# Cross attention: four small tail products replaced by one over a block-diagonal tile

### What does this kernel compute?

```python
NL, D, H, DFF = (6, 128, 16, 512)
HD = D // H
def _attn(q, k, v, mask):
    scores = jnp.einsum('bqhd,bkhd->bhqk', q, k) / np.float32(np.sqrt(HD))
    scores = jnp.where(mask[:, None, None, :], jnp.float32(-jnp.inf), scores)
    w = jax.nn.softmax(scores, axis=-1)
    return jnp.einsum('bhqk,bkhd->bqhd', w, v)
for i in range(NL):
    ...
    q = _rope((xn @ cq_w[i].T).reshape(B, L, H, HD))
    k = _rope((context @ ck_w[i].T).reshape(B, LC, H, HD))
    v = (context @ cv_w[i].T).reshape(B, LC, H, HD)
    a = _attn(q, k, v, ctx_mask).reshape(B, L, D) @ co_w[i].T
    x = x + a
```

### Which lines change?

The tails' value tile `cv1` becomes block-diagonal, 128 rows by 128 columns for each group of four heads: rows 32j to 32j+31 hold the values of head j in columns 32j to 32j+7 and a one in column 32j+8, and zeros elsewhere. One product over all 128 rows and 128 columns takes the place of four of 32 rows and 9 columns; it writes all of `o_ps`. The zeros and the ones are set once at the start by GpSimd; VectorE's copies (L1321) write the same number of elements at other places.

```diff
-        cv1 = sb("cv1", [P, HG, HD + 1])
+        cv1 = sb("cv1", [P, HG, P])
...
-        CONSTANTS = 5
+        CONSTANTS = 9
...
-            nc.gpsimd.memset(cv1[:, :, :], 1.0).then_inc(setup_done, 1)
+            nc.gpsimd.memset(cv1[:, :, :], 0.0).then_inc(setup_done, 1)
             nc.gpsimd.memset(minus_half[:, :], -0.5).then_inc(setup_done, 1)
-            pool.wait_ge(setup_done, CONSTANTS)
+            pool.wait_ge(setup_done, CONSTANTS - 4)
+            for j in range(4):
+                nc.gpsimd.memset(cv1[32 * j:32 * j + 32, :, 32 * j + HD:32 * j + HD + 1], 1.0).then_inc(setup_done, 1)
+                pool.wait_ge(setup_done, CONSTANTS - 3 + j)
...
-                    for j in range(4):
-                        r = slice(32 * j, 32 * j + 32)
-                        last = mm(o_ps[32 * j:32 * j + HD + 1, :], cv1[r, g, :], probs[(5 * g + 4) % PROBS][r, :],
-                                  start=False, stop=True, skip_group_check=True)
+                    last = mm(o_ps[:, :], cv1[:, g, :], probs[(5 * g + 4) % PROBS][:, :], start=False, stop=True,
+                              skip_group_check=True)
                 last.then_inc(pv_done, 1)
...
                     last = nc.vector.tensor_copy(
-                        cv1[r, :, 0:HD], l_ps[r, D:2 * D].rearrange("p (g j d) -> p g j d", g=HG, j=4)[:, :, j, :])
+                        cv1[r, :, 32 * j:32 * j + HD], l_ps[r, D:2 * D].rearrange("p (g j d) -> p g j d", g=HG, j=4)[:, :, j, :])
```

### What did one profiled run look like?

One profiled execution on the slowest core, in us unless ns is written; L12 is line 12 of the kernel. 1 busy time (PEld: TensorE's weight loads), 2 busy tenths in 40 slices (PEclk: granted clock), 3 DMA queues, 4 the chain that ended last, 5 costly groups with the idle time before them and its releaser, 6 DMA issues. The chain is left out here.

```text
span 3014.5 us, 56295 instructions
## 1 busy us (share of the span) xinstructions
PE 2659.2 (88%) x15462; PEld 1198.6 (40%) x15463; DVE 2061.6 (68%) x5179; ACT 1652.2 (55%) x2918; POOL 676.9 (22%) x903
## 2 busy tenths in 40 slices
PE   5658847899999999999999999999999999996698
PEld 3435521234334343343433434334343343332276
DVE  7762346577777877778777787777877778753345
ACT  4642201456666666666566665666656666664244
POOL 4532221122221212212122121221212212111000
PEclk9878955899999999999999999999999999998789
DMA  0003121121222212222122221222212122111000
GB/s 34 1 15 123 61 83 43 43 61 45 72 65 57 75 40 72 62 60 70 45 72 57 65 68 47 72 56 66 64 50 72 52 70 59 50 30 29 11 11 25
DMA packets 82611, 162.13 MB, mean 54 GB/s; under 512 B 28374, under 2 KB 69170, under 8 KB 76754
## 3 DMA queue, kind: packets, MB, share of 16 engines
q1 hardware_dynamic: 81298, 156.49, 18.7%
q0 software_dynamic: 1024, 2.10, 0.2%
HBM read 119.95 MB, written 36.25 MB: 52 GB/s over the span
## 5 line engine op out<-in xcount | busy, mean ns | idle before, releaser
L1241 ACT ACTIVATE tf_probs<-tf_s_ps 128x512 f32<-128x512 f32 x2016 | 1120.8, 596 | 640.0 <-PE tf_s_ps L1152 428.8
L1328 DVE TENSOR_REDUCE tf_neg_maxM<-tf_m_ps 128x1 f32<-128x512 f32 x1536 | 981.7, 682 | 242.0 <-PE tf_m_ps L1124 236.0
L1152 PE MATMUL tf_s_ps<-tf_q_hat,tf_k_hat 76*128 76x512 bf16 x1536 | 552.8, 392 | 52.0 <-ACT tf_probs L1241 39.6
L1124 PE MATMUL tf_m_ps<-tf_k_hat,tf_q_hat 73*128 73x512 bf16 x1536 | 526.1, 396 | 71.1 <-issue 33.1
L1178 PE MATMUL tf_o_ps<-tf_probs,tf_v_aug 128*9 128x512 f32 x3072 | 404.4, 605 | 1.7 <-ACT tf_probs L1241 0.5
L1336 DVE TENSOR_REDUCE tf_neg_maxC<-tf_m_ps 128x3 f32<-128x480 f32 (+2 forms) x552 | 307.5, 611 | 61.6 <-PE tf_m_ps L1135 59.4
L1152 PEld LDWEIGHTS tf_s_ps<-tf_q_hat,tf_k_hat 76*128 76x128 bf16 x1536 | 144.5, 98 | 417.5 <-ACT tf_probs L1241 331.2
L1124 PEld LDWEIGHTS tf_m_ps<-tf_k_hat,tf_q_hat 73*128 73x128 bf16 x1536 | 144.6, 99 | 381.1 <-DVE tf_neg_maxM L1328 199.3
L1253 ACT ACTIVATE tf_o_sb<-tf_o_ps 128x512 f32<-128x512 f32 x192 | 114.6, 597 | 168.3 <-PE tf_o_ps L1188 147.2
L883 POOL TENSOR_TENSOR tf_roped<-tf_own,tf_partner 128x512 f32<-128x512 f32 (+1 forms) x96 | 103.8, 1081 | 419.6 <-DVE tf_partner L1311 419.0
L1135 PE MATMUL tf_m_ps<-tf_ck_hat,tf_cq_hat 73*128 73x160 bf16 x1536 | 173.2, 238 | 19.8 <-DVE tf_neg_maxC L1336 13.6
(11 more groups left out here) (349 smaller groups left out, 3530.6 us busy)
## 6 DMA issues: line engine op xcount, KB each, us to landing
tf_q_hat<-tf_q_rows SPq DMA_DIRECT2D x24, 1152.0 KB
tf_k_hat<-tf_k_rows SPq DMA_DIRECT2D x72, 384.0 KB
tf_cq_hat<-tf_cq_rows SPq DMA_DIRECT2D x24, 1152.0 KB
tf_q_rows<-tf_parts_q SPq DMA_DIRECT2D x24, 384.0 KB, 2.5
tf_k_rows<-tf_parts_k SPq DMA_DIRECT2D x24, 384.0 KB, 2.5
tf_cq_rows<-tf_parts_cq SPq DMA_DIRECT2D x24, 384.0 KB, 2.5
tf_ck_hat<-tf_ck_rows SPq DMA_DIRECT2D x72, 120.0 KB
moe_w_in<-in_m_in_dram SPq DMA_DIRECT2D x8, 512.0 KB, 6.9
```

The costliest lines, as they stand in the source:

```text
L1124: mm(m_banks[st.bank_of("M", piece)][:, :], q_hat[b][0:ROWS_MAX, head, q * P:(q + 1) * P], k_hat[b][0:ROWS_MAX, head, :], start=True, stop ...
L1152: last = mm(out[:, :], k_hat[b][0:ROWS_ALL, head, kt * P:(kt + 1) * P], q_hat[b][0:ROWS_ALL, head, :], start=True, stop=True)
L1241: nc.scalar.activation(probs[c % PROBS][:, :], s_banks[st.bank_of("S", piece)][:, :], ACT.Exp)\
L1328: nc.vector.tensor_reduce(neg_max["M"][:, piece[2]:piece[2] + 1], m_banks[st.bank_of("M", piece)][:, :], AX.X, ALU.max, negate=True).then_ ...
```

### What were the times without the change?

| | before |
|---|---|
| median of 3 runs | 3015.44 us (3009.26 to 3018.32) |
| profiled execution | 3016.25 us, span 3014.5 us |
| TensorE matmul (PE) busy | 2659.2 us, 88% of the span |
| TensorE weight load (PEld) busy | 1198.6 us, 40% |
| VectorE busy | 2061.6 us, 68% |
| ScalarE busy | 1652.2 us, 55% |
| GpSimd busy | 676.9 us, 22% |

### What happened to the run time?

The edit hardly moved the run time (+0.5%).

The changed kernel takes 3028.98 us (median of 4 runs, 3026.66 to 3030.64) against 3013.77 us for the kernel before (4 runs): ratio 1.005, 95% interval 1.0032 to 1.0067. It is slower by 15 us. The profiled execution took 3026.66 us, its span is 3024.9 us, 10.4 us over the span of before. Run a second time, on another chip, it took 3025.81 us against 3013.54 us, ratio 1.0042 (1.0027 to 1.0058), 12 us slower.

The account below looks back on a forecast made before the run. TensorE was taken to bound the transformer; 1.9 us from the wide product and 3 us from the product behind it gave 5 us, cut to 3.5 for idle time and constants: 3012 us, 8 in 10 between 3003 and 3019.

Parts of the forecast that it names:

- The price of the wide product: In each of 96 tail groups, one full-array product costs 0.96 us against 0.98 for four small ones: 1.9 us saved.
- The estimate of the product behind it: TensorE's next product after each tail group gets 0.01 us cheaper, 0.10 for one in four: 3 us over 96.
- Those terms: Savings on TensorE from the cheaper tail product, 1.9 us, and the cheaper product behind it, 3 us: together 5 us.
- TensorE's idle time take back 1.5 of them: TensorE's idle time, about 4% of the transformer stretch, takes back part of the 5 us saved, leaving 3.5 us.
- The constants at the start: Four further constants set at the kernel's start may cost up to 1 us, once.
- the list of ways to the other side: For the tail products, only one way to a slowdown was named: 7 us more, 3022 us; slower overall got 0.09.
- a weight load wholly exposed: Loading 128 columns, 0.19 us, is not hidden: each wide product costs 1.05 us, not 0.98; 7 us more, 3022 us.

### Why was the prediction wrong?

**The main cause, which it had not.** The change made the kernel 15 us slower (12 us in a second measurement) because it made TensorE's code shorter. TensorE's instructions arrive in packets of 16.4 KB; that moving the code by 48 instructions one way and by 208 the other gives the same waits fits blocks of 256 instructions. Ahead of the layer loop 12 products of four instructions fell away, so the loop's first instruction moved 48 instructions forward, to within 16 instructions of a block's end. After each of four jumps back TensorE now waits for two blocks and not for one: 3.2 to 3.5 us (3.1 to 3.7 before), then, two products later, 1.6 to 2.3 us more. A pass of the loop takes 381.2 us on average in the four profiles that have this second wait (12 passes) and 378.4 us in four that have not (12 passes): 2.8 us a pass, 11 us for four jumps.

About 2.0 us of each 2.8 are the wait itself. Most of the rest lies right behind it, together with a lower clock. From a jump's first product to the feed-forward's first product (L1104, L1101 before) pass 36.5 to 39.2 us with the second wait, 37.3 on average, and 33.9 to 35.4 without, 34.7 on average (16 passes each). In the 32 us that start 5 us behind that first product the granted clock was 0.88 to 0.98 with the second wait, 0.95 on average, and 0.97 to 1.00 without, 0.99 on average. That the clock takes the remaining 0.6 us was not tested. These windows at the third jump, before and after (the granted clock is the third number from the end):

```profile
1825.95:1857.95 32.00, 30.55 (x172) 11.37 (x171) 27.38 (x66) 20.82 (x37) 10.87 (x15) 0.98 0.24 66
```

```profile
1830.43:1862.43 32.00, 30.55 (x169) 12.55 (x167) 26.12 (x63) 21.23 (x39) 10.84 (x15) 0.95 0.25 66
```

That this is the cause was shown from both sides. With 16 instructions of padding ahead of the loop the changed kernel took 3012.4 us against 3011.2 for the kernel before on that chip (ratio 1.0017, 0.9996 to 1.0037), the wide products untouched. With the wide product used only for the one unit ahead of the loop it took 3020.5 us (1.0041), with the wait at all four jumps. And the old kernel, with nothing of the change but 208 instructions of padding, had the wait at all four jumps, 2.0 to 2.2 us; it took 3035.0 us, of which about 12 us are the padding's own time.

**The price of the wide product was right.** The prediction had read 0.96 us for a float32 product over the whole array right behind a group of small ones, against 0.98 us for the four small ones. Measured were 0.96 us; the four small ones take 0.97 as a rule, so half of this small gain was there. The estimate of the product behind it (0.01 us less, 0.10 where it is a float32 product over the whole array) was close: 1.00 us became 0.93 for the values' product, which is 0.07.

**The gain did not come.** Those terms gave 5 us; the prediction let TensorE's idle time take back 1.5 of them and kept 3.5. The passes without the second wait take 378.4 us on average with four small products (before, and with the block-diagonal tile but four small products) and 378.4 us with the wide one, where the terms gave 0.8 us less. Part of it turned into a wait: ahead of the cross scores TensorE's idle time for the exponentials went from 3.1 us (kernel before) to 4.6 us (the changed one with 16 instructions of padding) between 1000 and 2600 us. The terms give 3.4 us for that stretch (272 products of L1156 are 17 units, 0.2 us each), so this wait took back 1.5 of them. The wait is 4.6 us in all four profiles with the wide product in the loop and 3.0 or 3.1 in the four with small ones there. Where the rest of the gain went was not found. Groups of that stretch, before and then padded:

```profile
L1156 PE MATMUL tf_s_ps<-tf_cq_hat,tf_ck_hat 76*128 76x512 bf16 x272 | 98.3, 381 | 3.1 <-ACT tf_probs L1241 3.1
```

```profile
L1159 PE MATMUL tf_s_ps<-tf_cq_hat,tf_ck_hat 76*128 76x512 bf16 x272 | 98.1, 381 | 4.6 <-ACT tf_probs L1244 4.6
```

So even where TensorE is busy 96% of the time, a saved 0.02 us need not reach the end.

**The constants at the start**, priced at up to 1 us, cost nothing: with the tile, its constants and copies and the four small products the kernel took 3013.2 us against 3013.5 (1.0002, 0.9987 to 1.0018).

**The step that failed** is the list of ways to the other side. It had only one, a weight load wholly exposed, 7 us; it took for granted that fewer instructions cannot cost anything. The profile of before had the warning: TensorE stood 3.1 to 3.7 us for "issue" ahead of the same product at each jump back (3.65, 3.08, 3.63 and 3.09 us), which is an engine that waits for nothing the profile shows, neither data nor a buffer. What the runs showed in its place is a second wait for instructions behind each jump, 2.8 us a pass and 11 us in all. The range, 3003 to 3019 us, left that out and missed the 3029. A smaller step failed too: the gain was to lose 1.5 us of 5 to idle time, and the passes show none of it (378.4 us either way).

**What stays open.** The second wait makes 11 of the 12 to 15 us. With it gone, the changed kernel is still 1 us (16 instructions of padding; not clear of noise) or 4 us (48; 1.0025, 1.0006 to 1.0045) over the kernel before, though its passes are not longer. The runs' clocks say where to look. In the 28 runs of the kernel before on that chip a mean granted clock lower by 0.01 goes with 17 us more, and the runs with 16 and 48 instructions of padding have 0.9335 and 0.932 on average against 0.935. On a line through those 28 runs the two lie 0.1 and 1.0 us above it, so a lower clock goes with nearly all of what is left. Why it was lower there was not found. The lower clock behind the loop, 0.63 against 0.73 in one execution each, may be part of the same, and may be chance.

### What carries over to other kernels?

Before pricing a change of TensorE's instruction count in a kernel with a loop, look at the idle time put down to "issue" behind the jump: if there is some, the place of the loop's head in the instruction stream can be part of the cost, and removing or adding instructions anywhere ahead of it can add or remove a wait in every pass. Test it by padding in idle time ahead of the loop: here 4 tiny products, in a wait of 10 us, took the second wait away. And the four small products, side by side in different rows and columns of the array, were already nearly one here: merging them gained 0.01 to 0.02 us of 0.98.

### What was not expected of the hardware?

- A jump back is followed by two fetches of 16.4 KB about 3 us apart; the first makes TensorE idle for 3.1 to 3.8 us, and in the kernels with the head close to a block's end it idles for 1.6 to 2.4 us more, two products later. A shift of the head by 16 instructions took this second wait away.
- A shift by 48 instructions one way and by 208 the other gave the same waits, as blocks of 256 would have it.
- The wait costs more than itself: the kernels with it lose 2.6 us on average in the first 37 us behind a jump, of which 2.0 are the wait; the granted clock in 32 us of it is 0.95 against 0.99.
- A float32 product over the whole array and 512 columns takes 0.86 us behind a bfloat16 product and 0.96 us right behind a group of four small ones; a tiny float32 product of 4 columns, in a row of 52, takes 22.32 / 52 = 0.43 us, so that padding of this kind is far from free once it outlasts the idle time.
